# TensorE's wait for the group-norm statistics is placed further down in its slot

**Profile.** How to read it: one execution, slowest core, us unless ns; L and a number is a source line. 1 busy time by engine, 2 the same in 40 slices (tenths; PEclk the granted TensorE clock), 3 DMA queues, 4 the chain that set the end, 5 groups by cost and what they waited for, 6 DMA issues and landing times.

```text
span 3297.3 us, 146814 instructions
## 1 busy us (share of the span) xinstructions
PE 3116.9 (95%) x60544; PEld 2641.3 (80%) x60544; DVE 2809.8 (85%) x4882; ACT 2384.0 (72%) x4705; POOL 2259.2 (69%) x2522
## 2 busy tenths in 40 slices
PE   4999999999999999999999999999999999999997
PEld 3778888888888888888888888888888888888885
DVE  4888888888888888888888888888888888888883
ACT  2577777777777777777777777777777777777774
POOL 4566767767767766767767667666677676677763
PEclk8999999999999999999999999999999999999995
DMA  3333333333333333333333333333333333332320
GB/s 86 79 87 85 94 85 86 94 84 87 93 86 87 92 86 85 92 88 86 92 86 85 91 89 86 87 91 83 88 94 83 86 94 83 86 96 73 75 64 24
DMA packets 385697, 280.20 MB, mean 85 GB/s; under 512 B 261931, under 2 KB 384908, under 8 KB 385036
## 3 DMA queue, kind: packets, MB, share of 16 engines
q1 hardware_dynamic: 384652, 270.69, 33.2%
q10 hardware_dynamic: 384, 0.11, 0.0%
HBM read 39.35 MB, written 38.54 MB: 24 GB/s over the span
## 4 chain that ended last, share of the span: by engine, by line
PE 59%; SPq 18%; ACT 8%; issue 7%; DMA 3%; DVE 3%; POOL 1%; ACTq 0%; DVEq 0%; POOLq 0%
PE pP L472 13%; PE pO L487 11%; SPq L335 8%; SPq L327 8%; PE pS L460 7%; PE pM L555 5%; DMA KE<-KS 3%; PE pM L572 3%; PE pM L561 3%; PE pM L442 3%; SPq L340 2%; ACT P L669 2%; PE pM L510 2%; PE pM L400 2%; PE pM L500 2%
## 5 line engine op out<-in xcount | busy, mean ns | idle before, releaser
L1061 POOL TENSOR_TENSOR T<-T,MX 128x588 f32<-128x588 f32 x1024 | 1214.2, 1186 | 532.4 <-DVE MX L832 531.5
L472 PE MATMUL pP<-K,T 113*128 113x113 f32 x6144 | 786.9, 264 | 41.7 <-ACT P L669 23.0
L825 DVE TENSOR_TENSOR T<-pS,table 128x588 f32<-128x588 f32 x1024 | 774.9, 757 | 42.3 <-PE pS L460 41.7
L832 DVE TENSOR_REDUCE MX<-T 128x12 f32<-128x588 f32 x1024 | 778.9, 761 | 27.0
L487 PE MATMUL pO<-V,P 128*49 128x18 f32 x24576 | 696.4, 197 | 50.4 <-ACT g L702 39.5
L472 PEld LDWEIGHTS pP<-K,T 113*128 113x128 f32 x6144 | 623.3, 141 | 128.3 <-issue 80.7
L669 ACT ACTIVATE P<-pP 128x588 f32<-128x588 f32 x1024 | 673.8, 658 | 68.3 <-PE pP L472 32.0
L487 PEld LDWEIGHTS pO<-V,P 128*49 128x49 f32 x24576 | 660.9, 126 | 57.6 <-ACT g L702 44.7
L1026 POOL TENSOR_TENSOR y<-Y 96x472 f32<-96x472 f32 x224 | 217.3, 970 | 482.0 <-ACT Y L746 482.0
L460 PE MATMUL pS<-KE,QS 128*64 128x196 bf16 (+1 forms) x8192 | 476.1, 233 | 21.3 <-DMA KE<-KS 13.7
L460 PEld LDWEIGHTS pS<-KE,QS 128*64 128x64 bf16 x8192 | 298.9, 109 | 136.5 <-issue 84.4
(11 more groups left out here) (94 smaller groups left out, 6034.5 us busy)
## 6 DMA issues: line engine op xcount, KB each, us to landing
KE<-KS SPq DMA_DIRECT2D x512, 147.0 KB
KS<-knh SPq DMA_DIRECT2D x768, 49.0 KB, 2.0
QS<-qnh SPq DMA_DIRECT2D x768, 49.0 KB
out<-tok_out SPq DMA_DIRECT2D x384, 84.0 KB
tok_in<-x SPq DMA_DIRECT2D x224, 84.0 KB
KS<-knl SPq DMA_DIRECT2D x384, 49.0 KB, 2.0
QS<-qnl SPq DMA_DIRECT2D x384, 49.0 KB
tok_in<-x SPq DMA_DIRECT2D x224, 63.0 KB
```

Of the source, the lines that this page charges most:

```text
L472: mm = pe.transpose(pP[:, c, QN * at:QN * at + QN], T[j % 4][0:QN, 2 * h:2 * h + 2, :], pick)
L825: dve.tensor_tensor(T[j % 4][:, :, 0:L].rearrange("p (b h) k -> p b h k", b=2), pS[:, :, 0:HALF].rearrange("p b (h k) -> p b h k", k=L), t ...
L832: dve.tensor_reduce(MX[j % 4][:, :], T[j % 4][:, :, 0:L], AX.X, ALU.max).then_inc(maxed, 1)
L1061: pool.tensor_tensor(t, t, MX[j % 4][:, :].unsqueeze(2).broadcast_to([128, HEADS, L]), ALU.subtract).then_inc(shifted, 1)
```

**Starting point.**

- median of 3 executions: 3295.98 us (3294.47 to 3297.8)
- profiled execution: time, span: 3299.13 us, 3297.3 us
- granted TensorE clock, mean: 0.985
- TensorE matmul busy: 3116.9 us (95%)
- VectorE busy: 2809.8 us (85%)
- ScalarE busy: 2384.0 us (72%)
- GpSimd busy: 2259.2 us (69%)

**Computes.**

```python
def _gn(v, G=32, eps=1e-05):
    g = v.reshape(B_, H_, W_, G, C_ // G)
    m = jnp.mean(g, axis=(1, 2, 4), keepdims=True)
    s = jnp.var(g, axis=(1, 2, 4), keepdims=True)
    return ((g - m) / jnp.sqrt(s + eps)).reshape(v.shape)

# layer 0: shifted-window attention, 7 x 7 windows, 12 heads of 8 channels
qkv = xw @ qkv_w.T + qkv_b
attn = jnp.einsum('bhqd,bhkd->bhqk', q * d ** (-0.5), k) + bias[None] + mask
out = jnp.einsum('bhqk,bhkd->bhqd', jax.nn.softmax(attn, axis=-1), v) @ proj_w.T + proj_b

# layer 1: a ratio of box sums (5 along W, 20 along the channels)
s = box_sum(x, 2, 5)
num = box_sum(s * s, 3, 20)
d = box_sum(box_sum(x * x, 2, 5), 3, 20)
num / (d * norm)

x = x + _L0_conv_ref(_gn(x), ...)
x = x + _L1_conv_ref(_gn(x))
```

**Patch.**

`wait_for_statistics(s)` moves down in TensorE's slot, behind `values`, `times_v`, `scores`, `wide_squares` and `deep_squares`, to directly in front of `turn_x`. On ScalarE the loop over the two norms is split, so that all pieces of kind `dev` come first, then all of `root`, then all of `scale`.

```diff
             for s in range(FIRST_SLOT, END_SLOT + 1):
-                wait_for_statistics(s)
                 for U in units(s, V_AT):
                     values(U)
                 for j in steps(s - 3) if s % 2 == 0 else []:
@@
                 for G in groups(s, DEEP_AT):
                     deep_squares(G)
+                wait_for_statistics(s)
                 for U in units(s, FILL_AT):
                     turn_x(U)
@@
                 for which, at in enumerate((NORM1, NORM2)):
                     for m in images(s, at["dev"]):
                         norm_deviation(m, which)
+                for which, at in enumerate((NORM1, NORM2)):
                     for m in images(s, at["root"]):
                         norm_root(m, which)
+                for which, at in enumerate((NORM1, NORM2)):
                     for m in images(s, at["scale"]):
                         norm_scale(m, which)
```

**Predicted.** The prediction took TensorE to bound the kernel in the steady part. With about 0 from NORM1 and 19.8 us from NORM2, it summed 3296 - 20 = 3276 us, range 3260 to 3292.

**Outcome.** New time over old: 0.9894, so faster.

The changed kernel takes 3262.1 us (median of 5 executions, 3258.79 to 3264.45) against 3297.7 us before (5 executions, 3294.47 to 3298.71): ratio 0.9894, 95% interval 0.988 to 0.9909, so 35.6 us or 1.1% less.

A forecast was written before the change was run, and what follows sets the result against it.

The forecast's parts named there:

- The wait is hidden by the work put in front of it, over a microsecond: In TensorE's slot at both norms: the work moved ahead outlasts the logarithm wait; upper bound 39.5 us, 1.2%.
- ScalarE's new order changes nothing: On ScalarE: the new order changes nothing, since the pieces of NORM1 and NORM2 fall into different slots.
- At NORM2 the gain stays, 31 x 0.64 = 19.8 us: Behind NORM2's variance: no normalise follows and VectorE comes along, so the gain should stay, 31 x 0.64 = 19.8 us.
- At NORM1 the gain is lost at the next wait for GpSimd's shift, "gain about 0": Behind NORM1's variance: what TensorE wins it should lose 3 us later at L472, gain about 0.
- The wait for the shift takes away what NORM1 wins: Behind NORM1's variance: TensorE's wait for GpSimd's shift, 8.2 us in 36 times, should rise by about 20 us.
- the NORM1 term: The forecast's share for the wait moved behind NORM1's variance: gain about 0.

**Why the prediction was right in its direction and wrong in half of its sum.**

The main cause of the 35.6 us: TensorE no longer stands idle 0.64 us in front of `times_v` at each of the two norms of an image (NORM1 before attention, NORM2 before the box layer), 39.5 us in 62 times before and none after. With the wait moved at the second norm (NORM2) alone the kernel took 21.1 us less, with it moved at the first (NORM1) alone 14.8 us less; together 35.9, against 35.6 for the whole change.

- *The wait is hidden by the work put in front of it, over a microsecond.* Right, though at NORM1 that work is 0.95 us from the start of `times_v` to the transposition of x (1.72 us at NORM2). It is enough: at NORM1 the logarithm is done 0.30 us before the transposition starts, and behind the first image no waiting is left at the new place.
- *ScalarE's new order changes nothing.* Right: its list of instructions is the same before and after, and the runs with one wait moved, which lack it, add up to the whole.
- *At NORM2 the gain stays, 31 x 0.64 = 19.8 us.* Right, a little small: the trace shows 0.71 us for each image, the run of this part alone 21.1 us.
- *At NORM1 the gain is lost at the next wait for GpSimd's shift, "gain about 0".* This is the step that failed. Its first half came as described: the shift hangs on ScalarE's normalise and doesn't move, TensorE's transposition behind it starts about 3.95 us after the variance in both kernels, and the wait for it rose by 22 us, from 8.2 to 30.3. What failed is the conclusion that the stretch then ends where it ended before. In the kernel before, ScalarE was the engine for which TensorE had to wait next: its next transposition started 0.15 us after the end of ScalarE's exponentials, and in front of the weights of the next image it stood idle 0.17 us for ScalarE's copy of the values. This stretch of ScalarE's work begins with its copy of x, which waits for the transposition of x, and that comes 0.70 us earlier. So those waits went: the next transposition came 0.12 us earlier behind the variance, the weights 0.42 us, the next image's projection 0.48 us (medians of 28 images), and over the run this part alone brought 14.8 us. With the transposition of x put back near its old place, `times_v` and VectorE as early as in the change, that 0.48 us fell to 0.11.
- *The wait for the shift takes away what NORM1 wins.* It does take something, but 0.23 us per image, not the whole 0.70: with GpSimd's pairing put behind the shift, the projection came 0.70 us earlier than before, and the kernel took 45.3 us less than the one before.

The measured time lies in the range, 2.1 us above its lower end: the sum put the NORM1 term at nothing, and it was the width of the range, not the reasoning about NORM1, that held the result.

**What to carry to other kernels.**

When a wait that is removed comes back in front of a later instruction, the gain is not yet lost: follow every engine that was released earlier, not only the one that waits, up to the point where all of them meet again, and compare distances from one fixed event in both traces. Put a wait directly in front of the first instruction that needs it; what stands between can be work that other engines are waiting for as well. When a saved wait reappears under another releaser's name, look at what that releaser was doing just before: here GpSimd paired first and shifted then, and swapping the two once per image was worth another 10 us.

**What the runs showed of the hardware that was not expected.**

In this kernel the table of waits understates what removing a wait gives back. It has 0.64 us for each of these waits, but `times_v` started 0.70 us earlier without it (0.96 us behind the variance before, 0.26 after), at a point where the record of the variance matmul, 0.33 us long, had not yet ended. At NORM2, where nothing is lost again, the distance to the next variance fell by 0.71 us and not by 0.64. Over 62 times 0.70 us is an estimate of 44 us rather than 39.5. The total times don't settle it: the best kernel here won 45.3 us, but it also shed some of the wait for GpSimd's shift that the kernel before had (8.2 us, 3.0 left). The Trainium skill, page "Perfetto Trace Analysis", section "Tensor Engine Instruction (MATMUL, LD_WEIGHTS)", says that the end of a matmul in a profile is computed from the instruction's size and not observed; these rows fit that, since the records of two neighbouring matmuls overlap by 0.07 us as soon as nothing holds the second back.
